# Row maxima turned by VectorE and carried by transfers; weight pieces and table scatters placed elsewhere in GpSimd's program

**Profiler page.** The page is one execution under the profiler, slowest core; times in us unless marked ns, Lnnn a source line. Parts: engine busy times, 40 slices in busy tenths (PEclk is TensorE's granted clock), DMA queues, the critical chain, the costliest instruction groups (busy, mean ns, idle before and its releaser), DMA issues.

```text
span 1380.9 us, 26539 instructions
## 1 busy us (share of the span) xinstructions
PE 1267.6 (92%) x8129; PEld 943.5 (68%) x8130; DVE 796.8 (58%) x1845; ACT 641.9 (46%) x1230; POOL 610.1 (44%) x929
## 2 busy tenths in 40 slices
PE   5888999999999999899999878199999999999997
PEld 3545666666656656566666557188888888888886
DVE  3564765666657656567666644255555555555553
ACT  4364564564654645554655632033433333334332
POOL 2333443443463563553544562334445444544442
PEclk9568999999999999999999989599999999999999
DMA  7112313313334434333333459286552225352221
GB/s 282 62 46 77 127 55 123 117 50 132 103 64 114 105 85 93 111 65 114 115 73 108 78 80 132 44 300 202 162 175 44 42 38 174 55 163 35 42 26 11
DMA packets 64973, 138.78 MB, mean 101 GB/s; under 512 B 13283, under 2 KB 35302, under 8 KB 64626
## 3 DMA queue, kind: packets, MB, share of 16 engines
q0 software_dynamic: 31072, 67.47, 20.5%
q1 hardware_dynamic: 33826, 70.32, 17.8%
HBM read 88.20 MB, written 51.54 MB: 101 GB/s over the span
## 4 chain that ended last, share of the span: by engine, by line
PE 62%; DMA 17%; POOL 8%; ACT 5%; issue 4%; DVE 4%; POOLq 0%; SPq 0%; DVEq 0%; ACTq 0%
PE bank L717 56%; DMA w_rest<-in_w_all 11%; DMA wsplit<-w_rest 6%; PE bank L1001 4%; POOL w_rest L1627 3%; ACT probs_t L1177 2%; DVE nmax L1433 2%; POOL id_table L1644 1%; ACT q_sb L1184 1%; POOL w_high L1625 1%; POOL wsplit L1631 1%; PE bank L993 1%; POOL probs_t L1608 1%; DMA id_table<-route_sb,slot_id 1%; ACT ot_sb L1193 0%
## 5 line engine op out<-in xcount | busy, mean ns | idle before, releaser
L1433 DVE TENSOR_REDUCE nmax<-bank 128x1 f32<-128x512 f32 (+3 forms) x512 | 221.0, 483 | 121.1 <-PE bank L717 119.6
L1177 ACT ACTIVATE probs_t<-bank 128x512 f32<-128x512 f32 (+1 forms) x384 | 181.2, 525 | 116.0 <-PE bank L717 115.7
L1215 ACT ACTIVATE g<-z 128x512 f32<-128x512 f32 x142 | 89.8, 632 | 268.6 <-DVE z L1559 268.6
L717 PE MATMUL bank<-wst,g1t_high 128*128 x568 | 182.1, 402 | 0.9 <-DVE g1t_low L1544 0.9
L1697 POOL DMA_INDIRECT out<-y_sb,sid x71 | 114.3, 1610 | 144.1 <-DVE y_sb L1580 58.9
L1608 POOL TENSOR_SCALAR_AFFINE_SELECT probs_t<-probs_t 128x256 f32<-128x256 f32 x256 | 98.0, 411 | 151.5 <-ACT probs_t L1177 151.1
L1559 DVE TENSOR_TENSOR z<-bank,b_sb 128x512 f32<-128x512 f32 x142 | 98.1, 691 | 66.9 <-PE bank L717 56.3
L717 PE MATMUL bank<-q_sb,k_sb 64*128 64x512 f32 (+3 forms) x512 | 92.8, 397 | 24.6 <-ACT probs_t L1177 15.4
L717 PEld LDWEIGHTS bank<-wst,g1t_high 128*128 128x128 f32 x568 | 101.5, 188 | 19.2 <-issue 1.1
L717 PE MATMUL bank<-wst,g2t_high 128*128 x568 | 110.2, 292 | 1.5 <-DVE g2t_low L1544 1.5
L717 PE MATMUL bank<-wst,g1t_low 128*128 x284 | 111.1, 391 | 0.0
(11 more groups left out here) (209 smaller groups left out, 2875.2 us busy)
## 6 DMA issues: line engine op xcount, KB each, us to landing
wst<-wsplit SPq DMA_DIRECT2D x8, 4096.0 KB, 14.2
w_rest<-in_w_all POOLq DMA_DIRECT2D x64, 256.0 KB, 3.0
wsplit<-w_high POOLq DMA_DIRECT2D x64, 256.0 KB
wsplit<-w_rest POOLq DMA_DIRECT2D x64, 256.0 KB
hrows<-h_sb SPq DMA_DIRECT2D x8, 528.0 KB, 9.3
x_in<-in_xT SPq DMA_DIRECT2D x8, 512.0 KB, 5.1
wb_raw<-in_lora_wb SPq DMA_DIRECT2D x8, 512.0 KB, 3.7
x1t<-in_xT SPq DMA_DIRECT2D x8, 512.0 KB, 4.2
```

Of the source, the lines that this page charges most:

```text
L717: return nc.tensor.matmul(*a, **k)
L1177: taken(nc.scalar.activation(probs_t[:, (2 * g + half) % PT_SLOTS, S * u:S * u + width], at(n, rd)[:, 0:width], ACT.Exp), n, rd)
L1215: nc.scalar.activation(g[:, :], z[:, :], ACT.Gelu).then_inc(s_g, 1)
L1433: ins = V.tensor_reduce(nmax[:, g % 2, half, i:i + 1], at(n, rd)[:, cols], AX.X, ALU.max, negate=True)
```

**Timings so far.**

| | before |
|---|---|
| median of 3 runs, us | 1386.09 (1380.09 to 1388.15) |
| profiled execution, its own time, us | 1383.24 |
| its span in the profile, us | 1380.9 |
| mean granted TensorE clock, share of full | 0.949 |
| PE busy | 1267.6 us, 92% |
| PEld (weight load) busy | 943.5 us, 68% |
| DVE busy | 796.8 us, 58% |
| ACT busy | 641.9 us, 46% |
| POOL busy | 610.1 us, 44% |
| attention and feed-forward stage | up to about 813 us |
| expert stage | about 884 us to the end |

**Computes.**

```python
def heads(w):
    return (x @ w).reshape(B, S, N_HEADS, D_HEAD).transpose(0, 2, 1, 3)   # 16 heads of 16
Q, K, V = (heads(W_Q), heads(W_K), heads(W_V))
scores = jnp.einsum('bhqd,bhkd->bhqk', Q, K) / D_HEAD ** 0.5 + causal
probs = jax.nn.softmax(scores, axis=-1)
out = jnp.einsum('bhqk,bhkd->bhqd', probs, V)
...
# then a LoRA feed-forward of each row, and a mixture of 8 experts, 2 per row:
h = gelu(jnp.einsum('bse,neh->bsnh', x, w1) + b1)
h = gelu(jnp.einsum('bsnh,nhk->bsnk', h, w2) + b2)
expert_out = jnp.einsum('bsnh,nhe->bsne', h, w3) + b3
```

**Patch.** The four matmuls and the two copies per pair are gone. VectorE writes both parts of the maxima into `m_parts`, turns them in blocks of 32 with one transpose into `m_turned`, and SyncE's queue transfers them with four transfers per pair into rows 24 to 31 of each block of 32 rows of `q_sb`; the layout of the selection matrix is changed to leave these rows free. GpSimd splits one piece per pair between its two calls of `allowed` and loads the next behind the second; no piece is handled behind the last pair. The scatters into the table go behind the last pair, for the batch before last instead of the one before that.

```diff
-M_ROW = 32
-MM_COLS = P + 2 * TB
-M_LAG, ST_LAG, PV_LAG, NORM_LAG, SCALE_LAG = 4, 5, 12, 20, 21
+M_AT = 24
+M_COLS, M_TILE = 4 * TB, 32
+ST_LAG, PV_LAG, NORM_LAG, SCALE_LAG = 5, 12, 20, 21
...
+        m_parts = sb("m_parts", [P, 2, M_TILE], F32R, part_a)
+        m_turned = sb("m_turned", [P, 2, M_TILE], F32, part_a)
...
+            def give_rows(rd, *pairs):
+
+                for g in pairs if rd.b is not None else ():
+                    n = rd.b * PAIRS + g
+                    sp.wait_ge(s_mturned, n + 1)
+                    for a in range(TB):
+                        sp.dma_start(q_sb[M_AT:P:M_TILE, g, :].bitcast(F32)
+                                     .rearrange("h (i a e) -> h i a e", a=TB, e=M_TILE)[:, :, a, :],
+                                     m_turned[a * M_TILE:a * M_TILE + M_COLS, n % 2, :]).then_inc(s_mrows[n % 2], 16)
...
                     load_in(b1_, e_next)
+                give_rows(rd, 0, 1)
                 if rd.p is not None:
                     wait_for(rd, free, x1s, v_x1)
...
+                        give_rows(rd, 2)
                         filled(sp, ("hid", KF - 1), rd)
                         sp.wait_ge(s_x1out, 16 * (rd.p + 1) + 1)
                         load_lora_first(e)
+                        give_rows(rd, *range(3, PAIRS))
...
                         if u == 0:
-                            drained(pe, ("m", g), rd)
+                            rows_landed(pe, b * PAIRS + g)
...
-                    if m is not None:
-                        n = ("m", m)
-                        vacant(pe, n, rd)
-                        pe.wait_ge(s_msplit, b * PAIRS + m + 1)
-                        for i in range(TB):
-                            ins = mm(at(n, rd)[:, i * P:(i + 1) * P], mm_sb[:, 2 * i:2 * i + P], id_r[:, :],
-                                     start=True, stop=True)
-                        done(ins, n, rd)
...
-                    if m is not None:
-                        n = ("m", m)
-                        filled(act, n, rd)
-                        for half in range(2):
-                            rows = slice(STRIP * half + M_ROW, STRIP * half + M_ROW + 2)
-                            ins = nc.scalar.copy(q_sb[rows, m, :], at(n, rd)[rows, :])
-                        taken(ins, n, rd)
...
+                            n = b * PAIRS + g
+                            V.tensor_copy(m_part(g, 0), nmax[:, g % 2, :, :]).then_inc(s_mhigh, 1)
+                            dve.wait_ge(s_mhigh, n + 1)
+                            V.tensor_tensor(m_part(g, 1), nmax[:, g % 2, :, :], m_part(g, 0).bitcast(F32), ALU.subtract
                                             ).then_inc(s_msplit, 1)
+                            dve.wait_ge(s_msplit, n + 1)
...
+                            if n > 1:
+                                rows_landed(dve, n - 2)
+                            V.transpose(m_turned[:, g % 2, :], m_parts[:, g % 2, :].bitcast(F32)).then_inc(s_mturned, 1)
...
                 for g in range(PAIRS):
+                    n = FIRST_PIECES + b * W_PIECES + g
                     allowed(rd, g, 1, (0, 3))
+                    if FIRST_PIECES < n <= NE * W_PIECES:
+                        split_piece(n - 1)
                     allowed(rd, g, 2, (1, 2))
-                    n = FIRST_PIECES + b * W_PIECES + g // 2
-                    if g % 2 == 0:
-                        load_piece(n)
-                    else:
-                        split_piece(n)
-                        put(b - 3, g // 2 * PUTS // 4, (g // 2 + 1) * PUTS // 4)
-                for k in range(W_PIECES - IN_STEPS):
-                    n = FIRST_PIECES + b * W_PIECES + IN_STEPS + k
                     if n < NE * W_PIECES:
                         load_piece(n)
-                        split_piece(n)
-
-            for q in range(B - 3, B):
-                put(q, 0, PUTS)
+                put(b - 2)
+
+            for q in range(B - 2, B):
+                put(q)
```

More of the change, by code:

```diff
@@ L92, in work_at @@
 def work_at(step):
-    return (chunk_at(step), chunk_at(step - ST_LAG), every(step - M_LAG, CHUNKS, PAIRS),
+    return (chunk_at(step), chunk_at(step - ST_LAG),
             every(step - PV_LAG, 2 * CHUNKS, QUADS), every(step - NORM_LAG, 4 * CHUNKS, KD),
@@ L122 @@
 BASE_AT = {0: 0, 1: 1, 2: 2, 3: 3, 15: 4, 16: 5, 18: 6, 19: 7}
-IN_STEPS = PAIRS // 2
 FIRST_PIECES = 4
@@ L164, in psum_plan @@
              "tail": [3, 7, 0, 1, 2], "st": [4, 5],
-             "pv": [PV_BANK], "led": [3, 7, PV_BANK]}
+             "pv": [PV_BANK], "end": [4, 5], "led": [3, 7, PV_BANK]}
     if not attends:
@@ L180, in psum_plan @@
     for step in range(STEPS):
-        score, late, m, quad, norm, scale = work_at(step) if attends else (None,) * 6
+        score, late, quad, norm, scale = work_at(step) if attends else (None,) * 5
         for half in range(2) if score is not None else ():
@@ L185, in psum_plan @@
             take(("st", *late, half), "st")
-        if m is not None:
-            take(("m", m), "score")
         if norm is not None:
-            take(("nn", norm), "score")
+            take(("nn", norm), "score" if step < TAIL_STEP else "end")
         if scale is not None:
-            take(("nr", scale), "score")
+            take(("nr", scale), "score" if step < TAIL_STEP else "end")
         for name, piece in fillers_at(step, attends, feeds, leads):
@@ L275, in build_kernel @@
         marks_sb = sb("marks_sb", [P, 3], F32, part_a)
-        mm_sb = sb("mm_sb", [P, MM_COLS], F32R, part_a)
-        id_r = sb("id_r", [P, P], F32R, part_a)
+        m_parts = sb("m_parts", [P, 2, M_TILE], F32R, part_a)
+        m_turned = sb("m_turned", [P, 2, M_TILE], F32, part_a)
         x1t = sb("x1t", [P, KD, S], F32, part_a)
@@ L441, in build_kernel @@
         s_msplit = sem("s_msplit")
+        s_mturned = sem("s_mturned")
+        s_mzero = sem("s_mzero")
+        s_mrows = [sem(f"s_mrows{i}") for i in range(2)]
         s_pmask = sem("s_pmask")
@@ L538, in build_kernel, with m_part, rows_landed @@
         key_tiles_width = [sum(S - kb * P for kb in chunk) for chunk in KEY_CHUNKS]
-        def m_parts(part):
-            return (mm_sb[:, 0:P].rearrange("p (h c) -> p h c", h=2)[:, :, M_ROW:M_ROW + 2 * TB]
-                    .rearrange("p h (i s) -> p h i s", s=2)[:, :, :, part])
+        def m_part(g, part):
+            return m_parts[:, g % 2, 0:M_COLS].rearrange("p (h s i) -> p h s i", h=2, s=2)[:, :, part, :]
+        def rows_landed(eng, n):
+            eng.wait_ge(s_mrows[n % 2], 16 * TB * (n // 2 + 1))
         before_b = [Round.total(i) for i in range(8)]
@@ L658, in turn @@
                                  h_sb[:, :, :]).then_inc(s_hout, 16)
+                else:
+                    give_rows(rd, *range(2, PAIRS))
             e0 = expert_of(0)
@@ L880, in turn @@
                         continue
-                    score, late, m, quad, norm, scale = work_at(step)
+                    score, late, quad, norm, scale = work_at(step)
                     if score is not None:
@@ L1157, in turn @@
                         act.wait_ge(s_sel_f, 32)
-                        nc.scalar.copy(id_r[:, :], id_f[:, :])
-                        nc.scalar.activation(mm_sb[:, :], sel_f[:, :, :].rearrange("p s c -> p (s c)")[:, 0:MM_COLS],
-                                             ACT.Identity, scale=0.0)
                         nc.scalar.copy(sel_sb[:, :, :], sel_f[:, :, :]).then_inc(s_sel, 1)
@@ L1167, in turn @@
                         continue
-                    _, late, m, quad, _, _ = work_at(step)
+                    _, late, quad, _, _ = work_at(step)
                     if late is not None:
@@ L1392, in turn @@
                         dve.wait_ge(s_sel_f, 32)
+                        V.memset(m_parts[:, :, M_COLS:M_TILE].bitcast(F32), 0.0).then_inc(s_mzero, 1)
                     if p is None and n == ("q", 0):
@@ L1416, in turn @@
                         continue
-                    score, _, m, _, norm, scale = work_at(step)
-                    quad = work_at(step - 1)[3]
+                    score, _, _, norm, scale = work_at(step)
+                    quad = work_at(step - 1)[2]
                     if quad is not None and quad % 2 == 1:
@@ L1437, in turn @@
                             drained(dve, ("s", g, u, 1), rd)
[L1438 to L1442, removed]
-                                            ).then_inc(s_msplit, 1)
+                            n = b * PAIRS + g
+                            V.tensor_copy(m_part(g, 0), nmax[:, g % 2, :, :]).then_inc(s_mhigh, 1)
+                            dve.wait_ge(s_mhigh, n + 1)
+                            V.tensor_tensor(m_part(g, 1), nmax[:, g % 2, :, :], m_part(g, 0).bitcast(F32), ALU.subtract
+                                            ).then_inc(s_msplit, 1)
+                            dve.wait_ge(s_msplit, n + 1)
+                            if n == 0:
+                                dve.wait_ge(s_mzero, 1)
```

(19 more changed lines are left out.)

**Predicted.** TensorE bounds the attention stage, but was to wait for selects behind GpSimd's chain of weight pieces: 80 us in six middle batches, 8 in the first, 3 in the last, +91 on 1386; predicted 1475 us, range 1440 to 1505.

**After the run.** The kernel now needs 5.7% more time.

The changed kernel took 1466.94 us (median; 1464.95 to 1467.89) against 1387.12 us before in the same comparison: ratio 1.0573, 95% interval 1.0531 to 1.0616. It is slower by 5.7%, inside the forecast range and 8 us under the forecast.

A forecast was written before the change was run, and what follows sets the result against it.

The forecast's parts named there:

- The chain of a piece, put at 8.77 us, sets the pace of the pairs: GpSimd's pairs: load and landing 3.02 us, cast to second store 3.36, landing of stores 2.38; pairs took about 6.9 before.
- A middle batch becomes 13.4 us longer, six of them 80 us: Middle attention batches: pair 7's last select ends at 324.4 us, so TensorE's last PV product, begun at 311.10 before, waits until 324.5.
- The first batch loses about 8 us: First attention batch: seven chains of weight pieces lengthen it by about 8 us.
- The last batch loses about 3 us: Last attention batch: with four weight pieces, it becomes about 3 us longer.
- The sum of +91: Whole kernel: 80 us from six middle batches, about 8 from the first, about 3 from the last, on 1386 us.
- The saved matmuls do not show while GpSimd sets the pace: TensorE, attention pairs: four turning matmuls saved, at most 0.67 us a pair, 5.4 a batch, already inside the select-wait bound.
- The rows' transfers cost nothing on the path: VectorE's transpose and four tiny transfers per pair: nothing on the path, though late rows could cost up to a microsecond a pair.

**Why the prediction was right in size, and where it missed.**

The main cause of the measured +5.7% is GpSimd's program between the pairs. A piece of experts' weights goes through one buffer, load, split, stores, next load, and with one piece per pair this chain takes 9.0 us where a pair of heads took 6.9. The triangle selects (GpSimd's zeroing of the causal triangles in the probabilities) stand in the same program, so TensorE, whose products with the values (PV products) need them, waited 94.6 us for them instead of 6.1. It was shown by experiment: with GpSimd's new order alone the kernel was 7.4% slower than before, with the maxima turned by VectorE and carried by transfers, and GpSimd's program as before (the maxima's part alone), 0.75% faster. With a second buffer, so that a load does not wait for the stores ahead, the whole change was 0.8% slower instead of 5.7%; with the load issued early and both selects ahead of the split as well it was 1.7% faster.

- **The chain of a piece, put at 8.77 us, sets the pace of the pairs.** Right. Measured 9.04 on average in batch 2, since some stores landed later (3.20 us of waiting against 1.44).
- **A middle batch becomes 13.4 us longer, six of them 80 us.** Right in the mean: 14.3 us each, 86.0 in all. That it is so close is in part luck. The 13.4 were worked out from batch 2, and batch 2 became 17.1 us longer (113.4 us against 96.4): with the slower chains its selects spanned 69.9 us, where the sum has 66.2. But batch 2 was the shortest of the six before; batch 5 had taken 105.1 us, with one wait of 5.0 us for a select, and became only 7.5 longer. The sum also left out that the last PV product took 3.95 us instead of 2.36 in batch 2, at a granted clock of 0.59 behind TensorE's wait.
- **The first batch loses about 8 us.** Wrong, and this is the step that failed: it was 6.0 us shorter. The chain was taken to lengthen this batch too. But in the kernel before, from pair 0's first select to pair 7's were 65.9 us, 9.4 per pair by the measure that gives 6.9 in batch 2, at a granted clock of 0.61: TensorE's own pace was slower than the chain of 8.8. In the changed kernel TensorE waited only 3.7 us for selects there. With the maxima's part alone the batch's last PV product began at 109.9 us, so the matmuls gave back 6.8 us, and GpSimd's new order took 0.8 of it (110.7).
- **The last batch loses about 3 us.** It lost 4.6.
- **The sum of +91.** Measured +84.7 in the profiled executions. It is near because errors cancel: 14 us too much for the first batch, 6 too little for the six middle ones and 1.6 for the last.
- **The saved matmuls do not show while GpSimd sets the pace.** Nearly right: with GpSimd's new order alone, matmuls kept, the profiled execution was 16.3 us longer than with the whole change, 7.4 of it in the first batch. There the matmuls cost more than the "at most" 5.4 us a batch that were forecast, which had been read at the full clock.
- **The rows' transfers cost nothing on the path.** Right for this kernel: TensorE waited 5.3 us for them in all. It is not so in general. With the maxima's part alone it waited 30.3 us, and with the scatters besides moved behind the batch's last pair and its four pieces 57.1, nearly all of it in the batches in whose pairs scatters into the table were under way. In the changed kernel the scatters of a batch run at 338 to 348 us, while the next batch's first rows are issued at 371.8.
- **Only the chain was named.** This was incomplete. With most of the chain taken away (second buffer, load ahead) the kernel was still 1.3% slower than before and TensorE waited 50.9 us for selects: load and split, some 4 us, stood between a pair's two selects, and there is little slack for that, as in the kernel before, where the last PV product of batch 2 began only 1.6 us behind its last select. Putting both selects first brought that kernel to 1.7% faster than before, with no wait for a select. In the changed kernel both act on the same selects, so their shares need not add: the second buffer took away 4.9 points of 5.7, and what the selects' place would have brought alone was not tried.

The Trainium skill's "DMA: Bandwidth & Descriptors", section "Anatomy of one DMA — SWDGE (gpsimd) path", gives a transfer a fixed part of about 2.0 us and bytes over 436 GB/s beside it. An estimate from that page for a piece of 256 KB is 2.6 us; the trace before has 3.02 from a load's issue to the cast that waits for it, and 2.94 from the last store's issue to the next load, so for an undisturbed piece the page is near, some 0.4 us low.

**What to carry to other kernels.**

When work of an idle-looking engine is packed closer, add up one unit's chain through its buffer, landings included, and compare it with the period of what it is packed into: GpSimd was 44% busy, and its chain of 8.8 us did not fit into pairs of 6.9. Then look at what stands in front of each instruction that another engine waits for, and put that one first. Check the pace stretch by stretch: a sum made in a middle batch does not hold for a first batch that runs at the lower clock.

**What the hardware showed that was not expected.**

While scatters of single 4-byte elements on GpSimd's queue were under way, small transfers on SyncE's queue landed late. With the maxima's part and the scatters moved behind the last pair and four pieces, rows turned at 334.46 us, whose transfers were issued by 336.9, were awaited until 350.8: a burst of eight scatters was issued from 333.2 to 343.3, and from 339 to 351 the transfer engines moved only 60 to 63 GB/s, where the mean over the span is 100. A scatter's own landing took 7.2 us at the median before and 12.1 in that kernel. The Trainium skill, "Trainium Kernel Development and Optimization", section "Key Constraints", says that transfers issued from the SyncE, ScalarE and GpSimd queues run on the same 16 engines and interleave; the delay across queues fits that, but no run here shows the interleaving itself. Whether the rows stood behind the scatters' elements or behind larger transfers that the scatters had slowed (the pieces' 256 KB loads and stores, two of 512 KB that SyncE issued at 337.1 and 337.5) was not separated; batches 1 and 2 had those without the scatters, and no wait for rows.
